# Choice and maxima in one stage, masks as extra rows, an opening in one stage, and attention's loads and reciprocals redone

## The diff under test

The transform and the first layernorm become one stage. The choice and the maxima become one stage: positions are turned into row numbers on chip, all gathers are issued at once, and the masks of all heads are written by one VectorE instruction as 16 further rows of the keys, one for each query tile, against 16 rows of ones and zeros in the queries; the mask matmul and GpSimd's masks go. In the attention, loads no longer wait for the memsets, the values are stored in an order that one transfer loads for a pair (GpSimd copies them beside the ones), the masks of the first block of chosen keys move to VectorE, and one reciprocal serves both heads of a pair. The output product is taken in three passes over halves instead of one in float32, and its input is loaded in four parts. `transform_phase`, `chosen_max_phase` and the old choice are no longer called.

```diff
...
                     sp.wait_ge(v_copied, stored + 1)
-                    sp.dma_start(v_dram[stored * P:(stored + 1) * P, :], vrow[:, stored % (2 * SUB), :]).then_inc(v_stored, 16)
+                    sp.dma_start(v_dram[:, :, stored, :], vrow[:, stored % (2 * SUB), :].rearrange("p (r d) -> p r d", d=DH)).then_inc(v_stored, 16)
                     stored += 1
...
-        heavy = m.sb("heavy", [K, 2, 2, BUDGET], F32R)
+        heavy = m.sb("heavy", [K, 2, 2, BLOCKS * P], F32R)
         v = m.sb("v", [P, 2, 2, NT, 2 * DH])
+        v_in = m.sb("v_in", [P, 2, 2, NT, DH])
         hv = m.sb("hv", [P, 2, 2, BLOCKS, 2 * DH])
-        far = m.sb("far", [P, 2, 2, BLOCKS])
+        far = m.sb("far", [P, NH, BLOCKS])
         ramp = m.sb("ramp", [P, T])
-        late = m.sb("late", [P, 4, TOK], F32R)
+        late = m.sb("late", [P, BLOCKS, 4, TOK], F32R)
         bandf = m.sb("bandf", [P, BAND])
         bands = m.sb("bands", [P, 3, TOK], F32R)
...
-        inv = m.sb("inv", [DH, 2, TOK])
-        orow = m.sb("orow", [DH, 2, T])
+        inv = m.sb("inv", [P, 2, TOK])
+        orow = m.sb("orow", [2 * DH, T])
...
-            sp.wait_ge(init, NINIT)
...
-                    sp.dma_start(v[:, s, a, :, 0:DH], v_dram[:, bass.ds(h * DH, DH)].rearrange("(n p) d -> p n d", p=P)).then_inc(done, 16)
                     sp.dma_start(heavy[0:3 * DH, s, a, :].bitcast(F32), heavyT_dram[bass.ds(h, 1)].rearrange("o k b -> k (o b)")).then_inc(done, 16)
                     sp.dma_start(hv[:, s, a, :, 0:DH], heavy_v_dram[:, :, bass.ds(h, 1), :].rearrange("b p o d -> p b (o d)")).then_inc(done, 16)
-                    sp.dma_start(far[:, s, a, :], far_dram[bass.ds(h, 1)].rearrange("o p b -> p (o b)")).then_inc(done, 16)
+                sp.dma_start(v_in[:, s], v_dram[:, bass.ds(pr * 2, 2)]).then_inc(pair_in[s], 16)
             def store(pr, s):
                 sp.wait_ge(scaled, (pr + 1) * NG * 2)
-                for a in range(2):
-                    sp.dma_start(attnT[bass.ds((pr * 2 + a) * DH, DH), :], orow[:, a, :]).then_inc(out_stored[a], 16)
+                sp.dma_start(attnT[bass.ds(pr * 2 * DH, 2 * DH), :], orow[:, :]).then_inc(out_stored, 16)
...
+        def late_masks(eng, u, pr, g):
+            n = P if u < BLOCKS - 1 else REST
+            for a in range(2):
+                z = (pr * NG + g) * 2 + a
+                back = z - 4
+                if back >= 0:
+                    reach(eng, scored, back // 2 // NG * PER * 2 + 2 * (back // 2 % NG * UNITS + u) + back % 2 + 1)
+                eng.tensor_scalar(late[0:n, u, z % 4, :], ramp[0:n, g * TOK:(g + 1) * TOK], far[0:n, pr * 2 + a, u:u + 1], NEG,
+                                  ALU.is_le, ALU.mult).then_inc(late_done[u], 1)
...
+            for pr in range(PAIRS):
+                pool.wait_ge(pair_in[pr % 2], (pr // 2 + 1) * IN)
+                reach(pool, summed, (pr - 1) * PER)
+                pool.tensor_copy(v[:, pr % 2, :, :, 0:DH], v_in[:, pr % 2]).then_inc(v_set, 1)
+                for g in range(NG):
+                    late_masks(pool, BLOCKS - 1, pr, g)
...
+            late_masks(dve, 0, 0, 0)
+            for pr in range(PAIRS):
+                for g in range(NG):
+                    k = pr * NG + g
+                    if k + 1 < PAIRS * NG:
+                        late_masks(dve, 0, (k + 1) // NG, (k + 1) % NG)
+                    dve.wait_ge(summed, pr * PER + (g + 1) * UNITS)
+                    reach(dve, scaled, (k - 1) * 2)
+                    dve.reciprocal(inv[:, k % 2, :], ot[:, g % 2, :]).then_inc(inverted, 1)
+                    dve.wait_ge(inverted, k + 1)
+                    if g == 0:
+                        reach(dve, out_stored, pr * 16)
+                    for a in range(2):
+                        top = 2 * DH * a
+                        dve.tensor_tensor(orow[DH * a:DH * (a + 1), g * TOK:(g + 1) * TOK], ot[top:top + DH, g % 2, :],
+                                          inv[top + DH:top + 2 * DH, k % 2, :], ALU.mult).then_inc(scaled, 1)
...
-            pe.wait_ge(w_in, 32 * KT)
             for n in range(NT):
+                pe.wait_ge(low, n // SUB + 2)
                 if n >= 4:
                     pe.wait_ge(added, n - 3)
-                for k in range(KT):
-                    mm = pe.matmul(acc[:, n % 4, :], at[:, k, n * P:(n + 1) * P], w[:, k, :], start=(k == 0), stop=(k == KT - 1))
+                cut = slice(n % SUB * P, (n % SUB + 1) * P)
+                for p, (ah, wh) in enumerate(PASSES):
+                    for k in range(KT):
+                        mm = pe.matmul(acc[:, n % 4, :], at[:, n // SUB % 2, ah, k, cut], w[:, wh, k, :],
+                                       start=(p == 0 and k == 0), stop=(p == 2 and k == KT - 1))
                 mm.then_inc(done, 1)
+        @block.scalar
+        def _(act):
+            act.wait_ge(w_in, 16)
+            act.activation(w[:, 0], w_whole[:, :, :], ACT.Copy).then_inc(high, 1)
+            for t in range(TT):
+                act.wait_ge(at_in[t], 16)
+                reach(act, done, (t - 1) * SUB)
+                act.activation(at[:, t % 2, 0], whole[:, t], ACT.Copy).then_inc(high, 1)
...
+            dve.wait_ge(high, 1)
+            dve.tensor_tensor(w[:, 1], w_whole[:, :, :], w[:, 0].bitcast(F32), ALU.subtract).then_inc(low, 1)
+            def lower(t):
+                dve.wait_ge(high, t + 2)
+                reach(dve, done, (t - 1) * SUB)
+                dve.tensor_tensor(at[:, t % 2, 1], whole[:, t], at[:, t % 2, 0].bitcast(F32), ALU.subtract).then_inc(low, 1)
+            lower(0)
+            lower(1)
             for n in range(NT):
+                t = n // SUB
+                if n % SUB == 0:
+                    dve.wait_ge(x_in[t], 16)
+                    if 1 <= t < TT - 1:
+                        lower(t + 1)
...
-        "c_place": (r + P * np.arange(T // P)).astype(np.float32),
+        "c_tiles": (np.arange(T) // P == np.arange(T // P)[:, None]).astype(np.float32),
+        "c_firsts": (P * np.arange(T // P, dtype=np.float32))[:, None],
...
+def choose_phase(nc, qk_dram, sums, kv_dram, pos_dram, far_dram, heads, band, tiles, places, ident, peaks_dram, heavyT_dram, heavy_v_dram,
+                 T, NH, DH, BUDGET, RECENT):
...
+        qk = m.sb("qk", [KM, 2, 2, T], F32R)
+        tilef = m.sb("tilef", [KM, T])
+        rows_in = m.sb("rows_in", [P, NH, BLOCKS, 4 * DH])
+        keys = m.sb("keys", [KM, NH, WIDE], F32R)
+        where = m.sb("where", [KM, NH, WIDE])
+        place = m.sb("place", [KM, 1])
...
+            for h in range(2):
+                load(h, h)
+            sp.wait_ge(pos_done, 1)
+            sp.dma_start(pos_dram, pos[:, :]).then_inc(pos_stored, 16)
+            sp.wait_ge(pos_stored, 16)
+            sp.dma_start(where[K:KM, :, :], pos_dram.rearrange("(o h) b -> o h b", o=1).to_broadcast([NT, NH, WIDE])).then_inc(where_in, 16)
...
+            turn_keys(0)
+            turn_keys(1)
+            pe.wait_ge(masked, 1)
+            for h in range(NH):
+                u = h % 2
+                pe.wait_ge(head_in[u], (h // 2 + 1) * 96)
+                for n, q in enumerate(order):
+                    lo = max(q * P - RECENT, 0)
+                    wide = (q + 1) * P - lo
+                    x = h * NT + n
+                    at = x % SLOTS
+                    reach(pe, peaked, x - SLOTS + 1)
+                    queries = qk[:, u, 0, q * P:(q + 1) * P]
+                    pe.matmul(sc[:, at, TOK - wide:TOK], idr[:, :], bandr[:, BAND - wide:BAND], start=True, stop=False)
+                    mm = pe.matmul(sc[:, at, TOK - wide:TOK], queries, qk[:, u, 1, lo:lo + wide], start=False, stop=True)
+                    if q:
+                        if n == 0:
+                            pe.wait_ge(keys_done, h + 1)
+                        mm = pe.matmul(sc[:, at, TOK:TOK + BUDGET], queries, keys[:, h, 0:BUDGET], start=True, stop=True)
+                    mm.then_inc(scored, 1)
+                    if n == NT // 2 and h + 2 < NH:
+                        turn_keys(h + 2)
...
+            pool.wait_ge(index_done, 1)
+            for h in range(NH):
+                for b in range(BLOCKS):
+                    n = P if b < BLOCKS - 1 else REST
+                    pool.indirect_dma_start(rows_in[0:n, h, b, :], None, kv_dram, bass.IndirectOffsetOnAxis(ap=index[0:n, b, h:h + 1], axis=0)).then_inc(gathered[h], 16)
...
+            dve.tensor_copy(pos[:, 0:BUDGET], found_at[:, :, :].rearrange("h r e -> h (r e)")[:, 0:BUDGET]).then_inc(pos_done, 1)
...
+            dve.memset(keys[0:K, :, BUDGET:WIDE].bitcast(F32), 0.0).then_inc(init, 1)
+            dve.tensor_copy(idr[:, :], idt[:, :]).then_inc(init, 1)
+            dve.tensor_copy(bandr[:, :], bandf[:, :]).then_inc(init, 1)
+            for u in range(2):
+                dve.tensor_copy(qk[K:KM, u, 0, :], tilef[K:KM, :]).then_inc(init, 1)
+                dve.memset(qk[K:KM, u, 1, :].bitcast(F32), 0.0).then_inc(init, 1)
```

(273 more changed lines are left out.)

372 lines of the change are left out of this document (160 added, 212 removed).

## What the kernel has to compute

```python
x = x + kda(layernorm(x))
x = x + ffn(layernorm(x))
x = x + sparse_attention(layernorm(x))
x = x + ffn(layernorm(x))

def sparse_attention(h):                       # after rotary embedding of q, k
    scores = q @ k.T / sqrt(d), causal
    tmp_sum = softmax(scores).sum(over queries)
    heavy = top_k(tmp_sum, int(0.1 * s))       # 204 keys per head
    mask = heavy[None, :] | (abs(i - j) <= int(0.1 * s))
    probs = softmax(where(mask, scores, neg))
    return (probs @ v) @ Wo.T
```

## The kernel as it stood

| what | us |
|---|---|
| median of 3 runs (lowest, highest) | 6848.62 (6837.99, 6852.76) |
| profiled execution: its time, its span | 6857.22, 6855.4 |
| busy over the span: PE, DVE, ACT, POOL | 5441.6 (79%), 4408.3 (64%), 2494.9 (36%), 2466.5 (36%) |
| transform: first matmul, store issued, next stage's first load | 14.79, 66.61, 79.95 |
| layernorm's last of four groups stored, projections' first load | 165.77 |
| choice begins, positions' store issued, maxima's first load | 5302.53, 5490.50, 5499.84 |
| attention's first load, its first matmul, its last product | 5814.28, 5854.29, 6190.19 |
| output product's first load, next stage's first load | 6195.72, 6273.37 |

### Profiler output for the unedited kernel

The page is one execution under the profiler, slowest core; times in us unless marked ns, Lnnn a source line. Parts: engine busy times, 40 slices in busy tenths (PEclk is TensorE's granted clock), DMA queues, the critical chain, the costliest instruction groups (busy, mean ns, idle before and its releaser), DMA issues. The chain is left out here.

```text
span 6855.4 us, 88414 instructions
## 1 busy us (share of the span) xinstructions
PE 5441.6 (79%) x29266; PEld 3952.9 (58%) x29266; DVE 4408.3 (64%) x6083; ACT 2494.9 (36%) x4668; POOL 2466.5 (36%) x2730
## 2 busy tenths in 40 slices
PE   1899968777777777777789989948787067896999
PEld 1688845555555555555557668837333056453887
DVE  3688868777777777777767732226676955673322
ACT  1455534333333333333356521112777000441211
POOL 0000036666666666666423211100000077670111
PEclk6999979888888888888899989969788566897999
DMA  4444442232222322232132110047321043543000
GB/s 133 164 171 163 164 133 62 69 81 69 62 64 70 79 67 63 70 78 69 41 109 86 45 62 19 19 134 257 77 55 38 0 96 93 109 96 126 28 19 34
DMA packets 662029, 578.97 MB, mean 84 GB/s; under 512 B 465952, under 2 KB 559472, under 8 KB 629680
## 3 DMA queue, kind: packets, MB, share of 16 engines
q1 hardware_dynamic: 660128, 572.42, 29.9%
q0 software_dynamic: 1536, 1.69, 0.1%
HBM read 390.19 MB, written 183.82 MB: 84 GB/s over the span
## 5 line engine op out<-in xcount | busy, mean ns | idle before, releaser
L303 PE MATMUL proj_acc<-proj_xn,proj_w 128*128 128x512 f32 x3072 | 698.9, 389 | 6.2 <-ACT proj_decay L369 5.4
L303 PEld LDWEIGHTS proj_acc<-proj_xn,proj_w 128*128 128x128 f32 x3072 | 576.0, 188 | 129.2 <-ACT proj_decay L369 8.4
L1565 POOL TENSOR_TENSOR scan_stage<-scan_X,scan_k 128x384 f32<-128x384 f32 (+3 forms) x448 | 467.2, 1071 | 480.3 <-PE scan_bc_ps L1360 469.4
L946 POOL TENSOR_TENSOR ffn_hid_low<-ffn_hid,ffn_hid_high 128x512 fp32r<-128x512 f32 x128 | 164.8, 1288 | 1092.8 <-ACT ffn_hid_high L936 1092.8
L999 DVE TENSOR_TENSOR ffn_hid<-ffn_gate,ffn_l 128x512 f32<-128x512 f32 x128 | 88.0, 688 | 585.1 <-PE ffn_l L882 352.2
L395 DVE SCALAR_TENSOR_TENSOR proj_y<-proj_raw,proj_cw,proj_y 128x2048 f32<-128x2048 f32 x144 | 338.5, 2351 | 121.6 <-ACT proj_y L344 110.3
L2266 DVE TENSOR_REDUCE csum_peak<-csum_sc 128x1 f32<-128x1024 f32 (+7 forms) x384 | 337.7, 910 | 116.9 <-PE csum_sc L2187 65.4
L882 PE MATMUL ffn_g<-ffn_xn,ffn_w 128*128 128x512 f32 x1536 | 374.1, 393 | 10.4 <-issue 10.4
L1723 DVE TENSOR_REDUCE scan_us<-scan_P 128x64 f32<-128x320 f32 x512 | 365.7, 714 | 17.6
L1360 PE MATMUL scan_bc_ps<-scan_stage,scan_ones 128*128 128x512 f32 x512 | 364.4, 801 | 11.8 <-POOL scan_stage L1565 10.0
L882 PE MATMUL ffn_l<-ffn_xn,ffn_w 128*128 128x512 f32 x1536 | 369.8, 390 | 0.0
(11 more groups left out here) (275 smaller groups left out, 13626.8 us busy)
## 6 DMA issues: line engine op xcount, KB each, us to landing
scan_abar<-decays SPq DMA_DIRECT2D x64, 1024.0 KB, 4.7
csum_qk<-qk SPq DMA_DIRECT2D x96, 256.0 KB
cmax_qk<-qk SPq DMA_DIRECT2D x96, 256.0 KB
attend_qk<-qk SPq DMA_DIRECT2D x96, 256.0 KB
xnT<-ln_xt SPq DMA_DIRECT2D x64, 256.0 KB, 3.8
proj_beta_rows<-beta SPq DMA_DIRECT2D x16, 1024.0 KB, 8.0
stream_k<-proj_y SPq DMA_DIRECT2D x16, 1024.0 KB, 3.9
stream_beta_k<-proj_resb SPq DMA_DIRECT2D x16, 1024.0 KB, 4.0
```

The lines of the kernel that those rows point to most:

```text
L303: mm = pe.matmul(acc[:, (j * TT + t) % 8, :], w[:, u, wh, j, k, :], xn[:, xh, k, t * TOK:(t + 1) * TOK], start=(p == 0 and k == 0), stop=( ...
L1565: return pool.tensor_tensor(out, a, b, ALU.mult)
```

## Expected

Four stretches run one after another behind barriers, so savings add: 38 + 104 + 12 + 30 + 12 - 4 = 192 us, giving 6656 us, range 6618 to 6700. GpSimd bounded the choice, TensorE attention.

## Measured

The kernel now needs 3.2% less time.

The changed kernel takes 6633.67 us (6624.22 to 6643.04) against 6848.38; the ratio is 0.9683, with a 95% interval of 0.967 to 0.9697. The forecast was 6656, in a range of 6618 to 6700. In the profiled executions the span went from 6855.4 to 6635.1 us, 220.3 less (214.7 by the medians).

| stretch | before | after | saved | forecast |
|---|---|---|---|---|
| opening | 165.8 | 129.3 | 36.5 | 38 |
| choice and maxima | 511.8 | 370.8 | 140.9 | 116 |
| attention | 381.4 | 352.5 | 29.0 | 30 |
| output product | 77.7 | 64.3 | 13.4 | 12 |

What follows compares the result with a forecast made beforehand.

Steps and rivals of the forecast that it cites:

- the scoring: Choice stage, scores and maxima of query tiles: 294 us would become 190, so 104 us less.
- Opening: Transform and first layernorm merged: some 127 us instead of 166, with butterflies still 35, so 38 us less.
- the way to it: From the positions' store to the first score: two stages' loads in one leave about 12 of 24 us, 12 less.
- The step that names the old pace setter: Choice: GpSimd, busy 231 of 294 us with masks alone and also issuing the gathers, sets the pace.
- a slow TensorE: Choice after the change: this or VectorE's 174 us then bounds, put at 190 us; the range allows half clock.
- The forecast's 24 us: Choice: time from the positions' store at 5490.5 to the first score, taken as 5514.
- Attention: Attention stage: 8 us less over all pairs and 22 at its start, 30 us less together.
- the pairs: Attention: with TensorE busy 38.6 of 40 us, shorter reciprocals and halved masks save hardly 1 us each, 8 in all.
- loads that no longer wait for the memsets: Start of attention, where TensorE works 13 of 56 us: they give back about 18 us.
- The danger named in the prediction: VectorE's queue between attention's groups: some 6.8 us in each of 32, 217 us, about 6873 us; chance of slower 0.03.
- Output product: Last product: TensorE busy 57 of 78 us, three passes replace four and the splits hide, 12 us less.
- Stores of values: Stage storing the values: finer stores cost perhaps 4 us.

## Afterwards

### Why the prediction was right, and which terms were off

**Main cause.** The kernel became faster because GpSimd no longer writes a mask for every tile of 128 queries. It had needed 0.97 us for each of 240 masks and some 31 us for the gathers between them, and TensorE and VectorE waited for it: the scoring of 16 heads took 290.4 us and takes 158.1. With GpSimd's masks and the gathers between them put back, the scoring took 290.3 us again, with no idle time of GpSimd that another engine caused, and the kernel took 6766.68 us; with the same fourth matmul over a constant tile instead it took 6637.43 and the scoring 158.2. The other three stretches together gave 79 us; of these only the wait at the start of attention was tried by itself, and the rest is read from the stages' ends.

**Opening (forecast 38 us, measured 36.5).** The reasoning was that loads and tiles share a stretch and the butterflies still stand alone behind it. That is what the trace shows: the butterflies begin at 81 us, when the last tile is done, and their store is issued at 116.3. The forecast's parts (27, 50, 35 and 13 us) make 125, where it wrote 127; the stage took 129.3, and the 4 us lie in the loads and tiles.

**Choice (forecast 104 for the scoring and 12 for the way to it; measured 132.3 and 7.6).** The forecast said that GpSimd sets the pace of the scoring and that VectorE or a slow TensorE would bound it afterwards. The step that names the old pace setter was right; the new pace was mis-sized. The forecast put 190 us where 158 were measured, from two readings. It took 174 us of VectorE, the busy time of maxima that each stood alone, as the floor. A maximum alone shows 0.72 us; in a run without gaps the next one starts before the last is through. In the kernel before (timeline of VectorE: start, duration, idle before):

```profile
5557.57 0.72 DVE L2527 TENSOR_REDUCE cmax_peak<-cmax_sc 128x1 f32<-128x536 f32 x1 [0.34 <-PE cmax_sc L2472]
5558.64 0.72 DVE L2527 TENSOR_REDUCE cmax_peak<-cmax_sc 128x1 f32<-128x536 f32 x1 [0.34 <-PE cmax_sc L2472]
```

and in the changed one, eight of a longer row without a gap:

```profile
5554.54 5.07 DVE L2862 TENSOR_REDUCE choose_peak<-choose_sc 128x1 f32<-128x536 f32 x8
```

Eight in 5.07 us, less 0.72 for the last, make a pitch (from one start to the next) of 0.62 us for 536 columns. The Trainium skill's page "Vector Engine (DVE) Microarchitecture Reference" (section 5.2) gives 1.0417 ns a column and about 75 ns an instruction after queue overlap, which for 536 columns would be an estimate of 0.63 us; the trace agrees with its 0.62. Over the whole scoring some maxima are narrower. The last twelve heads, 192 maxima, ran in one such row:

```profile
5515.57 115.95 DVE L2862 TENSOR_REDUCE choose_peak<-choose_sc 128x1 f32<-128x536 f32 x192 [2.75 <-PE choose_sc L2791]
```

That is 9.66 us a head; sixteen heads make 154.6, and 3.4 us of waits between rows fill up the 158. With VectorE's maximum cut from 536 columns to 268 the scoring took 147.4 us, so VectorE set the new pace, and TensorE with its loads stood 10.7 us behind it.

The second reading was that TensorE might stay slow. Its granted clock was 0.70 in the old scoring, where it waited for GpSimd again and again (55.8 us in 75 waits), and 0.98 in the new one, where such waits are gone; it fell back to 0.75 when the masks came back (63.8 us in 119 waits, none longer than 2.9). These are means of two levels, full speed and half of it: with the masks back the clock was 1.00 from 5535 to 5540 us and 0.50 from 5544 to 5550. The low clock was a result of the pace and not its cause. The Trainium skill's page "TensorE: Matmul & The Clock Gate" (section "A second HAM failure mode: psum-queue depth-cycling") says of another kernel that TensorE idled briefly between groups of matmuls so often that its clock swung between the two levels; the trace agrees, 0.75 with the waits for GpSimd and 0.98 without them.

The forecast gave no separate term to dropping one of four matmuls a tile, and rightly: put back over a constant tile, it cost nothing that could be measured (158.2 us against 158.1).

The way from the positions to the first maximum gave 7.6 us and not 12. VectorE runs some 8 us of copies and memsets between the positions (5453.6) and the row numbers (5461.9), so the gathers start that much later, and TensorE then waits 7.3 us for the first of them. None of those copies and memsets reads a position; whether they could run before the search was not tried. The forecast's 24 us ended at 5514, where its window began, and not at the first score of the kernel before, which came later:

```profile
5515.88 0.63 PE L2464 MATMUL cmax_sc<-cmax_qk 96*128 96x332 f32 x1
```

**Attention (forecast 30, measured 29.0).** The forecast was 8 us for the pairs, 18 for loads that no longer wait for the memsets and 4 for shorter last reciprocals. TensorE at full clock was taken as the limit of a pair, and rightly: from store to store a pair went from 40.05 to only 38.98 us although VectorE's reciprocals were halved in number (4 a pair at 3.36 us where 8 had been) and GpSimd's masks too. Six such steps make 6.4 us. The start gave 14.1 us up to the first matmul, 10.2 of which return when the loads wait for the memsets again, and 6.4 more before the first pair was stored; the end gave 2.1. So the wait was priced too high, and 6.4 us that the forecast did not name, and that no run explains, made up for it: that the sum fits within 1 us is luck. The danger named in the prediction, that VectorE's queue of masks, reciprocals and products puts itself between the groups, did not come: TensorE is busy for all 39 of 39 us of a pair. In the program, masks for the next group are issued before the wait for this one.

**Output product (forecast 12, measured 13.4).** The forecast took a quarter off TensorE's time by three passes in place of the float32 product, and expected the splitting to be hidden. TensorE's busy time fell from 56.8 to 45.6 us. The first matmul came 12.7 us after the stage's start where it had been 14.9, so the splits did not delay it.

**Stores of values (forecast 4 lost, measured 0.2).** The stage took 201.18 us before and 201.34 with the finer stores.

The sum of the terms was 192 us against 220 in the traces, and the scoring alone was 28 us off.

### What to carry over

A mask that depends on position can be a few further rows of the contraction, written once for all heads, instead of a tile per step from a slow engine; first see in the waits and in the spacing of the follower's instructions which engine sets the step. When such an engine is taken out, size the new limit by the follower's pitch in a gapless run and not by the mean of instructions that stood alone, look whether a clock that was low during the waits rises with them gone (here from 0.70 to 0.98), and look for what stands next: here TensorE with its loads, some 10 us below the new pace. Halving the work of engines beside a TensorE that is busy for 38.6 of 40 us gave about 1 us a pair.

### What was not expected of the hardware

Almost a third more matmuls (1016 recorded against 778 in the same 158 us) left TensorE's busy time at 152 against 150 us and the stretch unchanged. The recorded durations of matmuls overlap: the three of a tile have means of 0.41, 0.32 and 0.26 us, which is more than the tile's step of 0.62, so a busy share near 1 did not say that there was no room. And a reciprocal of 512 columns takes 3.36 us over 128 partitions (attention after the change) as over 32 (before it), against 0.69 for a product of that length.
